# A graph-attention and feed-forward kernel on one core: the first of ten node tiles multiplied in plain float32, low parts made on GpSimd, edge counts and logit columns moved

## The chip, the cores and the metric

The kernel runs on one core of one Trainium2 chip. Its time is the device time of one execution in microseconds; the median of three runs before the change was 758.33 us (758.28 to 758.34). Five engines work side by side: TensorE (PE), VectorE (DVE), ScalarE (ACT), GpSimd (POOL) and SyncE (SP, which here only starts transfers). Each runs its own list of instructions in order and waits on semaphores that other engines raise.

## The reference, cut to what matters

There are 1250 nodes with 768 features and 21250 edges. Only the first matrix product of the first attention layer, its logits and the edge counts are touched by the change:

```
xn = layernorm(x)                       # 1250 x 768
h  = (xn @ W1.T).reshape(1250, 8, 128)  # 768 -> 1024
a_src = einsum('nhc,hc->nh', h, att_src)     # 8 logits a node
a_dst = einsum('nhc,hc->nh', h, att_dst)
e = leaky_relu(a_src[src] + a_dst[dst], 0.2) # per edge
alpha = softmax of e over the edges of one dst
out = relu(segment_sum(alpha * h[src], dst) + b1)
...   # a second attention layer of 1 head, a residual, a routed feed-forward block
```

## The kernel before, in words

All is float32. Where TensorE's fast form is used (`F32R`), a number is split in two: the high part is the value rounded to that form, the low part is the rest, and a product is the sum of three: high x high (part 0), high x low (part 1), low x high (part 2).

**Tiles.** The nodes are cut into NT = 10 tiles of 125. Phase 1 (up to about 167 us) makes h for every tile; the attention heads (L1085, L1104) and everything behind them follow and are not touched. `FUSED` is 8: tiles 0 to 7 get their 16 logits as 16 extra columns of the product (W1 widened from 1024 to 1040 columns by `watt1`), tiles 8 and 9 get them by separate products (`logit_products`).

**One tile in phase 1** goes DVE `statistics(t)`, POOL `scale_of(t)` (two ops on 125 x 1), ACT `normalise(t)` (xn), PE `turn(t)` (six transposes into banks 3 and 4), ACT `rows_turned(t)` (copies xT and xT_hi), DVE `rows_lower(t)` (xT_lo = xT - xT_hi, 128 x 750), PE `products(t)` (three parts over three pieces of columns, banks 6, 7 and 5, six k steps each: 54 products), ACT `features_out(t)` (three copies to h1st, raises `h1_out`), DVE `column_out(t)` (the 8 + 8 logit columns out of bank 5, raises `col_done`). `products(t + 1)` begins with waits for `h1_out` and `col_done` of tile t, since it writes the same banks. `logit_turn(t)` turns the 8 source logits into rows, which DVE `rows_of(t)` copies out; `turn(t + 2)` waits for that.

**Edge counts.** For each tile PE also builds a dense count matrix in banks 0 to 2 (`count_edges(t)`) as products of one-hot matrices that DVE compares out of the edge lists (`one_hots(t)`: five times hotr, 125 x 1500, and hotk, 125 x 750, float16, five pairs of buffers that PE must have read before DVE writes them again). ACT takes the logarithm (`log_counts`), DVE `mend(t)` fixes the empty entries, SP stores and loads it.

**W1.** Two transfers of 1.5 MB each bring W1 (`w1_sb`). ACT casts its six k slices to `w1_hi`, DVE subtracts to get `w1_lo` (which lies in the memory of `w1_sb`). 32 products with `w1n_sb` (L1046) and six transposes (L1052) give `watt1`, the 16 extra columns.

**What sets the order.** The lists are written by hand in each engine's block. Before, PE goes: turn(0), part 0 of tile 0 on banks 6 and 7, count(0), turn(1), parts 1 and 2 of tile 0, the 32 products, count(1), the six transposes, the third piece of tile 0, count(2); and then for i = 1 to 9: turn(i + 1), products(i), count(i + 2). DVE goes: the edge lists' preparation and statistics(0), one_hots(0), the six w1_lo, xT_lo of tile 0, one_hots(1), and then tile by tile.

Of the kernel before, what the change touches and what calls it, by code (L numbers as in the profile page):

```python
# [21 lines left out]
F32 = mybir.dt.float32  # L22
# [85 lines left out]
def gnn_ffn_kernel(nc, x, src_cols, dst_cols, dst_rows, W1, W1T, as1T, ad1T, b1c, W2, W2T, as2T, ad2T,  # L108
# [7 lines left out]
    with ctx:  # L116
# [21 lines left out]
        asc = [sb(f"asc{p}", [NP, H]) for p in range(2)]  # L138
# [99 lines left out]
        xT_lo_first = sb("xT_lo_first", [128, KD, NP], F32R, p1)  # L238
        h1st = [sb(f"h1st{p}", [NP, HC], F32, p1) for p in range(2)]
        rows1 = sb("rows1", [H, 2, N], F32, p1)  # L240
        tile_rows = [sb(f"tile_rows{p}", [2 * H, NP], F32, p1) for p in range(2)]
        p1.close()
# [78 lines left out]
        w1_in = [sem(f"w1_in{i}") for i in range(2)]  # L321
        ffn_in, bias_in, edges_in = sem("ffn_in"), sem("bias_in"), sem("edges_in")
        attz_set = sem("attz_set")
        wattp, watt_done = sem("wattp"), sem("watt_done")
        x_in = [sem(f"x_in{p}") for p in range(2)]
# [231 lines left out]
        def _(pool):  # L557
# [37 lines left out]
            pool.dma_start(row_d[:, :, 0:ROWN], rows1[:, :, 0:ROWN]).then_inc(rows_stored, 16)  # L595
            pool.wait_ge(rows_out, FUSED)
# [47 lines left out]
        def _(act):  # L644
# [3 lines left out]
            for k in range(0, KD, 3):  # L648
                act.dma_start(w1_sb[:, k:k + 3, 0:HC], W1T.rearrange("(k p) n -> p k n", p=128)[:, k:k + 3, :]
                              ).then_inc(w1_in[k // 3], 16)  # L650
# [8 lines left out]

            def rows_turned(t):  # L660
                p = t % 2
                act.wait_ge(xt_full, t + 1)
                freed(act, h1_full, t - 1)
# [43 lines left out]
            normalise(1)  # L707
            rows_turned(1)
            log_counts(0)
            normalise(2)  # L710
            log_counts(1)
            features_out(0)
            load_x(4)
            for i in range(1, NT):
                if i > 1:
                    features_out(i - 1)
                    if i + 3 < NT:
                        load_x(i + 3)
                if i + 1 < NT:
                    log_counts(i + 1)  # L720
# [3 lines left out]
                if i + 2 < NT:  # L724
                    normalise(i + 2)

# [184 lines left out]
        def _(pe):  # L911
# [50 lines left out]
            def logit_products(t):  # L962
# [3 lines left out]
                if j == 0:  # L966
                    pe.wait_ge(h1_out, FUSED)
                    pe.wait_ge(col_done, FUSED)
# [13 lines left out]
            def logit_turn(t):  # L982

                pe.wait_ge(col_done, t + 1)
                pe.wait_ge(xT_ready, t + 3)
                pe.transpose(bank[4][0:H, TURNED:TURNED + NP], asc[t % 2][:, :], ident[0:NP, 0:NP]
                             ).then_inc(rows_full, 1)

            def spread_last(j):
# [3 lines left out]
                if j == 0:  # L993
                    pe.wait_ge(col_done, FUSED)
                    pe.transpose(bank[3][0:NP, NP:2 * NP], asc[ROWT % 2][:, 0:1].to_broadcast([NP, NP]), ident[0:NP, 0:NP])
# [5 lines left out]
            def products(t, parts=(0, 1, 2), pieces=None):  # L1001
                freed(pe, h1_out, t)
                if t < FUSED:
                    freed(pe, col_done, t)


                low = xT_lo if t else [xT_lo_first]
                for part, (rows, weights) in enumerate(((xT_hi, w1_hi), (xT_hi, w1_lo), (low, w1_hi))):
                    if part not in parts:
                        continue  # L1010
                    if part == 2:
                        pe.wait_ge(xT_lo_done, t + 1)
                    for b, c0, c1 in pieces or (THIRDS if t < FUSED else HALVES):
                        for k in range(KD):
                            if t == 0 and b == 6 and part < 2:
# [8 lines left out]
                    if 0 < t <= FUSED and part == 1:  # L1024
# [5 lines left out]
                if t > 0 or pieces == THIRDS[2:]:  # L1030
                    mm.then_inc(h1_full, 1)

            spans_turned()
            turn(0)
            pe.wait_ge(xT_ready, 1)
            products(0, parts=(0,), pieces=THIRDS[:2])
# [3 lines left out]
            turn(1)  # L1040
            products(0, parts=(1, 2), pieces=THIRDS[:2])
            pe.wait_ge(w1n_in, 16)
            pe.wait_ge(attz_set, 3)
            for h in range(H):
# [3 lines left out]
            mm.then_inc(wattp, 1)  # L1048
            count_edges(1)
            pe.wait_ge(watt_done, 1)  # L1050
# [4 lines left out]
            pe.wait_ge(watt_done, 3)  # L1055
            products(0, pieces=THIRDS[2:])
            count_edges(2)
            for i in range(1, NT):
# [4 lines left out]
                products(i)  # L1063
                if i + 2 < NT:
                    count_edges(i + 2)
# [320 lines left out]
        def _(dve):  # L1386
# [37 lines left out]
            s.then_inc(span_step, 1)  # L1424
            dve.tensor_copy(srcf[:, :], srci[:, :])
# [7 lines left out]
            dve.wait_ge(span_turned, 1)  # L1433
            dve.tensor_reduce(vm[:, :], bank[2][0:2 * NW, 0:NS], mybir.AxisListType.X, ALU.max).then_inc(span_step, 1)
# [13 lines left out]
            statistics(0)  # L1448
# [74 lines left out]
            def column_out(t):  # L1523
                dve.wait_ge(h1_out, t + 1)
                freed(dve, rows_full, t - 1)
                dve.tensor_copy(asc[t % 2][:, :], bank[5][0:NP, LOGIT0:LOGIT0 + H])
                dve.tensor_scalar(nad1[:, :, t], bank[5][0:NP, LOGIT0 + H:LOGIT0 + 2 * H], SLOPE - 1.0, None, ALU.mult
                                  ).then_inc(col_done, 1)
# [14 lines left out]

            def rows_lower(t):
                p = t % 2
                dve.wait_ge(xT_ready, t + 1)
                low = xT_lo[p] if t else xT_lo_first
                dve.tensor_tensor(low[:, :, :], xT[p][:, :, :], xT_hi[p][:, :, :].bitcast(F32), ALU.subtract
                                  ).then_inc(xT_lo_done, 1)
# [61 lines left out]
            for i in range(FUSED):  # L1611
                if i > 0:
                    column_out(i - 1)
                    rows_lower(i)
                ahead = one_hots(i + 2, *ahead)
                if i > 0:
                    rows_of(i - 1)
                if i + 3 < NT:
                    statistics(i + 3)
                mend(i + 1)  # L1620
            column_out(FUSED - 1)
            logits_out(FUSED)
            rows_lower(FUSED)
# [3 lines left out]
            rows_lower(NT - 1)  # L1627
# [371 lines left out]
```

## Time and profile before

| | |
|---|---|
| median of 3 runs | 758.33 us (758.28 to 758.34) |
| the profiled execution's own time | 758.19 us |
| span of its profile | 756.4 us, so 1.79 us lie around the span |
| PE busy | 719.8 us (95%) |
| DVE busy | 541.2 us (72%) |
| ACT busy | 370.2 us (49%) |
| POOL busy | 77.4 us (10%) |

Busy time of one engine can overlap that of another. A row of the timeline gives start, duration, engine, line, operation, output and inputs; in brackets stands how long the engine had been idle before and what released it. The chain of waits is the work that ended last, followed back from the end. Ends of TensorE rows are modelled, and rows of one engine overlap slightly. The profile leaves out the buffer number in a name (`w_lo` is `w1_lo` in phase 1, `xT_hi` either of two buffers).

### The profile page before, as it was taken

How to read it: one execution, taken by the hardware profiler on the slowest of the kernel's cores; microseconds unless marked ns; L12 is line 12 of the kernel's file. 1: busy time of each engine (PE TensorE's matmuls, PEld its weight loads, DVE VectorE, ACT ScalarE, POOL GpSimd, SP SyncE). 2: the span in 40 equal slices, each digit the busy share in tenths (PEclk: the TensorE clock that was granted, in tenths of full speed). 3: DMA queues.
4: the chain of work that ended last, by engine and by line, in shares of the span. 5: the costliest groups of instructions: out<-in, count | busy, mean ns of one | idle time of the engine just before them, and what ended most of it. 6: DMA issues, size and time to landing. Idle time of an engine off the chain costs nothing.

```text
span 756.4 us, 12941 instructions
## 1 busy us (share of the span) xinstructions
PE 719.8 (95%) x4567; PEld 658.0 (87%) x4567; DVE 541.2 (72%) x983; ACT 370.2 (49%) x698; POOL 77.4 (10%) x94
## 2 busy tenths in 40 slices
PE   1879999988999999999999999999999999999988
PEld 1769999867899999999999999999988898888965
DVE  5999898588999999999999653325568452727241
ACT  3333344347789888888988852112322323222200
POOL 2011212000000000000000000000133230222210
PEclk9989999998999999999999999999999999999999
DMA  8326565568211312121160020001782534224001
GB/s 298 132 89 174 156 188 152 168 180 282 97 46 57 102 34 69 34 68 47 54 200 0 1 55 0 1 0 34 220 278 76 179 106 165 90 70 168 21 27 56
DMA packets 39772, 78.97 MB, mean 104 GB/s; under 512 B 4057, under 2 KB 25500, under 8 KB 38829
## 3 DMA queue, kind: packets, MB, share of 16 engines
q1 hardware_dynamic: 34057, 60.60, 26.6%
q10 hardware_dynamic: 4484, 13.82, 5.4%
q0 software_dynamic: 1184, 3.92, 1.8%
q8 instruction: 30, 0.49, 0.3%
q14 instruction: 17, 0.14, 0.1%
HBM read 63.04 MB, written 15.29 MB: 104 GB/s over the span
## 4 chain that ended last, share of the span: by engine, by line
PE 88%; DVE 6%; ACT 3%; issue 2%; DVEq 1%; POOL 0%; DMA 0%; SPq 0%; ACTq 0%; POOLq 0%
PE bank L1104 22%; PE bank L1244 13%; PE bank L1085 12%; PE bank L1173 11%; PE bank L1017 11%; PE bank L1319 5%; PE bank L1339 4%; PE bank L943 2%; PE bank L1225 1%; PE bank L1120 1%; DVE y L1826 1%; PE bank L958 1%; PE bank L1291 1%; ACT w_hi L706 1%; PE bank L1307 1%
## 5 line engine op out<-in xcount | busy, mean ns | idle before, releaser
L1104 PE MATMUL bank<-PT,h1s 125*128 125x250 f32 x800 | 175.8, 374 | 0.0
L1104 PEld LDWEIGHTS bank<-PT,h1s 125*128 125x128 f32 x800 | 148.6, 190 | 15.6
L1658 DVE SCALAR_TENSOR_TENSOR L<-asb,nadh 125x1250 f32<-125x1250 f32 x80 | 118.0, 1517 | 6.7 <-PE bank L1085 4.8
L747 ACT COPY PT<-bank 125x500 f32<-125x500 f32 x200 | 100.1, 596 | 40.1 <-PE bank L1085 40.1
L1666 DVE CUSTOM_DVE_ANT_0 L<-L,LC 125x1250 f32<-125x1250 f32 x80 | 113.4, 1456 | 0.0
L734 ACT ACTIVATE L<-L,nm 125x1250 f32<-125x1250 f32 x80 | 107.7, 1370 | 2.1 <-DVE nm L1670 2.1
L1085 PEld LDWEIGHTS bank<-ident,L 125*125 125x125 f32 x800 | 95.4, 192 | 7.6 <-ACT L L734 4.8
L1085 PE MATMUL bank<-ident,L 125*125 125x125 f32 x800 | 96.5, 277 | 4.9 <-ACT L L734 4.6
L1836 DVE TENSOR_TENSOR x2f<-bank,x2f 125x384 f32<-125x384 f32 x20 | 10.3, 551 | 58.6 <-PE bank L1339 58.6
L1503 DVE TENSOR_TENSOR hotr<-iota,r 125x1500 f16<-125x1500 f16 x50 | 46.8, 935 | 3.1 <-issue 3.1
L1017 PE MATMUL bank<-w_hi,xT_hi 128*125 128x352 f32 (+2 forms) x168 | 37.1, 371 | 8.2 <-ACT w_hi L706 4.1
L1244 PE MATMUL bank<-h_hi,PT_hi 125*125 125x384 f32 x200 | 43.3, 355 | 1.3 <-ACT PT_hi L844 1.3
L1017 PEld LDWEIGHTS bank<-w_hi,xT_hi 128*125 128x125 f32 x168 | 30.5, 208 | 12.0 <-issue 4.7
L1731 DVE COPY as2c<-bank 125x1 f32<-125x1 f32 x10 | 1.6, 159 | 54.4 <-ACT h_hi L810 54.4
L1339 PE MATMUL bank<-fc_sb,gT 128*125 128x384 f32 x120 | 40.2, 486 | 0.0
L1319 PE MATMUL bank<-yT,fc_sb 128*128 128x250 f32 x180 | 39.2, 375 | 0.7 <-ACT yT L850 0.7
L1244 PE MATMUL bank<-h_lo,PT_hi 125*125 125x384 f32 x200 | 39.5, 340 | 0.0
L1244 PEld LDWEIGHTS bank<-h_hi,PT_hi 125*125 125x125 f32 x200 | 33.8, 186 | 5.5 <-ACT PT_hi L844 3.3
L684 ACT COPY h1st<-bank 125x352 f32<-125x352 f32 (+2 forms) x28 | 11.2, 472 | 55.7 <-PE bank L1017 55.7
L1244 PE MATMUL bank<-h_hi,PT_lo 125*125 125x384 f32 x200 | 38.4, 338 | 0.0
L1319 PEld LDWEIGHTS bank<-yT,fc_sb 128*128 128x128 f32 x180 | 33.8, 189 | 5.0 <-ACT yT L850 0.9
L836 ACT ACTIVATE L<-L,nm 125x1250 f32<-125x1250 f32 x10 | 13.4, 1340 | 50.3 <-DVE nm L1800 50.2
(226 smaller groups left out, 1152.4 us busy)
## 6 DMA issues: line engine op xcount, KB each, us to landing
asb<-src_logit_rows SPq DMA_DIRECT2D x7, 1250.0 KB, 6.0
atom_w<-in_atom_inT SPq DMA_DIRECT2D x5, 1152.0 KB, 12.5
atom_w<-in_atom_outT SPq DMA_DIRECT2D x5, 1152.0 KB, 10.1
log_count_scratch<-LCw SPq DMA_DIRECT2D x10, 546.9 KB
LC<-log_count_scratch SPq DMA_DIRECT2D x10, 546.9 KB
LCt<-log_count_scratch SPq DMA_DIRECT2D x10, 546.9 KB
h_scratch<-h1st ACTq DMA_DIRECT2D x10, 448.0 KB
h1s<-h_scratch SPq DMA_DIRECT2D x7, 560.0 KB
```

What stands on the lines that cost most here:

```text
L734: e = act.activation(L[r][:, :], L[r][:, :], ACT.Exp, bias=nm[q][:, t:t + 1], scale=1.0, accum_out=den[q][:, t:t + 1])
L747: act.copy(PT[(k - lag) % 2][:, 2 * b:2 * b + 2, :], bank[TBANK[b]][0:NP, 0:2 * GW].rearrange("p (s n) -> p s n", s=2)).then_inc(tb_evac, 1)
L1017: mm = pe.matmul(bank[b][0:NP, 0:c1 - c0], rows[t % 2][:, k, :], weights[:, k, c0:c1], start=(part == 0 and k == 0), stop=(part == 2 and k ...
L1085: mm = pe.transpose(bank[TBANK[b]][0:NP, (2 * s + j) * NP:(2 * s + j + 1) * NP], L[(2 * (k - lag) + j) % 4][:, (2 * b + s) * NP:(2 * b + s ...
L1104: mm = pe.matmul(bank[2 + (k - lag) % 2][:, 0:GW], h1s[q][:, s, :], PT[(k - lag) % 2][:, s, :], start=(s == 0), stop=(s == NT - 1))
L1173: mm = pe.matmul(bank[2 * p + b][0:NP, 0:w], rows[p][:, k, :], weights[:, k, c0:c0 + w], start=(part == 0 and k == 0), stop=(part == 2 and ...
L1244: mm = pe.matmul(bank[2 + 2 * j + b][0:NP, 0:HALF], rows[:, s, j * NP:(j + 1) * NP], features[:, s, b * HALF:(b + 1) * HALF], start=(term ...
L1319: mm = pe.matmul(bank[6 + m // 2][:, (m % 2) * GW:(m % 2 + 1) * GW], fc1_sb[:, k, m * 128:(m + 1) * 128], yT[:, k, :, :].rearrange("p j n ...
L1339: mm = pe.matmul(bank[down_bank(i, j) + b][0:NP, 0:HALF], gT[:, m, j * NP:(j + 1) * NP], fc2_sb[:, m, b * HALF:(b + 1) * HALF], start=(m = ...
L1503: dve.tensor_tensor(hotr[w][:, :, :, :], iota2[:, 0:GW, :].unsqueeze(1).to_broadcast([CE, TRIP, GW, 2]), r16[:, ds(2 * pair, 2 * TRIP)].re ...
L1658: dve.scalar_tensor_tensor(L[r][:, :], asb[q][0:NP, 1, :], nadh[q][:, t:t + 1], asb[q][0:NP, 0, :], ALU.add, ALU.max).then_inc(stt_done, 1)
L1666: dve.tensor_tensor_reduce(out=L[r][:, :], in0=L[r][:, :], in1=LC[:, t, :], scale=1.0, scalar=-3e38, op0=ALU.add, op1=ALU.max, accum_out=m ...
```

## The change

Tile 0 is multiplied in plain float32 straight from W1 as its six slices land (`first_products`, one transfer a slice instead of one for three), so it needs neither high nor low parts; its 16 logit columns come from six small products (`first_columns`) and go out by DVE's `first_column_out`. The six `w1_lo` and the `xT_lo` of tiles 1 to 9 are made by POOL. On PE count(0) comes behind tile 0, count(1) and the pieces of tile 1 are interleaved with the making of `watt1`, and later counts follow the preceding tile: count(i + 1) stands behind products(i) or between its parts, where count(i + 2) stood behind it. ACT copies the 16 logit columns to `cols` as the last step of `features_out`, and raises `h1_out` after that; DVE only scales eight of them from `cols`. `logit_turn` moves from behind part 1 to behind part 0. DVE does statistics(0) ahead of the preparation of the edge lists.

```diff
@@ GpSimd @@
+            def rows_lower(t):
+                p = t % 2
+                pool.wait_ge(xT_ready, t + 1)
+                freed(pool, logit_full, t - FUSED + 1)
+                pool.tensor_tensor(xT_lo[p][:, :, :], xT[p][:, :, :], xT_hi[p][:, :, :].bitcast(F32), ALU.subtract
+                                   ).then_inc(xT_lo_done, 1)
-            for t in range(NT):
+            scale_of(0)
+            scale_of(1)
+            for k in range(KD):
+                pool.wait_ge(w1_hi_done, k + 1)
+                if k < KD - 1:
+                    pool.wait_ge(w1_used, k + 1)
+                else:
+                    pool.wait_ge(h1_full, 1)
+                pool.tensor_tensor(w1_lo[:, k, 0:HC], w1_sb[:, k, 0:HC], w1_hi[:, k, 0:HC].bitcast(F32),
+                                   ALU.subtract).then_inc(w1_lo_done, 1)
+            rows_lower(1)
+            for t in range(2, FUSED):
                 scale_of(t)
+                if t > 2:
+                    rows_lower(t - 1)
...
@@ ScalarE @@
+                if 0 < t < FUSED:
+                    freed(act, rows_full, t - 1)
+                    freed(act, col_done, t - 1)
+                    c = act.copy(cols[t % 2][:, :], bank[5][0:NP, LOGIT0:LOGIT0 + 2 * H])
                 c.then_inc(h1_out, 1)
...
             normalise(0)
-            rows_turned(0)
+            first_turned()
             for k in range(KD):
-                if k % 3 == 0:
-                    act.wait_ge(w1_in[k // 3], 16)
+                act.wait_ge(w1_in[k], 16)
                 act.copy(w1_hi[:, k, 0:HC], w1_sb[:, k, 0:HC]).then_inc(w1_hi_done, 1)
...
@@ TensorE @@
+            def first_products():
+                pe.wait_ge(xT_ready, 1)
+                for k in range(KD):
+                    pe.wait_ge(w1_in[k], 16)
+                    for b, c0, c1 in THIRDS:
+                        c1 = min(c1, HC)
+                        mm = pe.matmul(bank[b][0:NP, 0:c1 - c0], xT_first[:, k, :], w1_sb[:, k, c0:c1],
+                                       start=(k == 0), stop=(k == KD - 1))
+                    mm.then_inc(w1_used if k < KD - 1 else h1_full, 1)
...
+            products(1, parts=(2,), pieces=THIRDS[:2])
+            turn(2)
+            first_columns()
+            products(1, pieces=THIRDS[2:])
             count_edges(2)
-            for i in range(1, NT):
+            for i in range(2, NT):
                 if i == NT - 2:
                     logit_products(i)
                 if i < NT - 1:
                     turn(i + 1)
-                products(i)
-                if i + 2 < NT:
-                    count_edges(i + 2)
+                if i == NT - 2:
+                    count_edges(NT - 1)
+                if i < 4 or i >= NT - 2:
+                    products(i)
+                    if i < 4:
+                        count_edges(i + 1)
+                else:
+                    early = (0, 1) if i < 6 else (0,)
+                    products(i, parts=early)
+                    count_edges(i + 1)
+                    products(i, parts=range(len(early), 3))
@@ VectorE @@
             ahead = one_hots(0, *plan_of(0))
-            for k in range(KD):
-                dve.wait_ge(w1_hi_done, k + 1)
-                dve.tensor_tensor(w1_lo[:, k, 0:HC], w1_sb[:, k, 0:HC], w1_hi[:, k, 0:HC].bitcast(F32),
-                                  ALU.subtract).then_inc(w1_lo_done, 1)
-            rows_lower(0)
...
+            statistics(3)
+            first_column_out()
+            ahead = one_hots(2, *ahead)
+            mend(1)
+            for t in range(3, NT):
+                rows_of(t - 3)
+                if t + 1 < NT:
+                    statistics(t + 1)
+                ahead = one_hots(t, *ahead)
+                if t > 3:
+                    column_scaled(t - 3)
+                mend(t - 1)
```

Where the lists stand against each other, word for word. **POOL, after the two statistics of tiles 0 and 1**: before, its list goes straight from one tile's two small ops to the next.

```order
L584 TENSOR_TENSOR rstd1<-var1,powers 125x1 [waits stat_step]
L586 TENSOR_SCALAR nmr1<-mv1,rstd1 125x1 [waits rstd_ready]
L584 TENSOR_TENSOR rstd0<-var0,powers 125x1 [waits xn_ready,stat_step]
L586 TENSOR_SCALAR nmr0<-mv0,rstd0 125x1 [waits rstd_ready]
L584 TENSOR_TENSOR rstd1<-var1,powers 125x1 [waits xn_ready,stat_step]
```

After the change the six low parts of W1 and the first of x stand between them (`w1_used` is raised by each slice's float32 products, `w1_hi_done` by ACT's cast).

```order
L585 TENSOR_TENSOR rstd1<-var1,powers 125x1 [waits stat_step]
L587 TENSOR_SCALAR nmr1<-mv1,rstd1 125x1 [waits rstd_ready]
L606 TENSOR_TENSOR w1_lo<-w1_sb,w1_hi 128x1024 [waits w1_used,w1_hi_done] x5
L606 TENSOR_TENSOR w1_lo<-w1_sb,w1_hi 128x1024 [waits h1_full,w1_hi_done]
L594 TENSOR_TENSOR xT_lo1<-xT1,xT_hi1 128x750 [waits xT_ready]
L585 TENSOR_TENSOR rstd0<-var0,powers 125x1 [waits xn_ready,stat_step]
L587 TENSOR_SCALAR nmr0<-mv0,rstd0 125x1 [waits rstd_ready]
```

Seven wide ops have come in ahead of the statistics of tile 2, and one for each later tile. **PE, behind the transposes of tile 0** (banks 6, 7 and 5 hold the three pieces of columns): before, high parts on two pieces.

```order
L958 MATMUL bank4<-ident,xn0 128x125 x2
L1017 MATMUL bank6<-w1_hi,xT_hi0 125x352 [waits w1_hi_done,xT_ready]
L1017 MATMUL bank6<-w1_hi,xT_hi0 125x352 [waits w1_hi_done] x5
L1017 MATMUL bank7<-w1_hi,xT_hi0 125x352 x6
L925 TENSOR_LOAD plan [waits plan_ready,consts_made]
```

After, the first slice of W1 in all three pieces, then the next (rows for slices 2 to 5 left out), and count(0) behind the transposes of tile 1.

```order
L998 MATMUL bank4<-ident,xn0 128x125 x2
L1084 MATMUL bank6<-w1_sb,xT_first 125x352 [waits w1_in0,xT_ready]
L1084 MATMUL bank7<-w1_sb,xT_first 125x352
L1084 MATMUL bank5<-w1_sb,xT_first 125x320
L1084 MATMUL bank6<-w1_sb,xT_first 125x352 [waits w1_in1]
...
L998 MATMUL bank3<-ident,xn1 128x125 [waits xT_ready,xn_ready]
L998 MATMUL bank3<-ident,xn1 128x125 x3
L998 MATMUL bank4<-ident,xn1 128x125 x2
L965 TENSOR_LOAD plan [waits plan_ready,consts_made]
```

The whole of tile 0 now stands ahead of the first count, and nothing of it waits for `w1_hi` or `w1_lo`. **PE, from products(5) to products(6)**: before, count(7) stands between the last products of one tile and the transposes that lead to the next (its middle left out; L934 opens the banks, L948 closes them).

```order
L1017 MATMUL bank5<-w1_hi,xT_lo1 125x336 x6
...
L934 MATMUL bank0<-iota2,zeros16 125x16 [waits ln_done]
...
L948 MATMUL bank0<-iota2,zeros16 125x16
L958 MATMUL bank3<-ident,xn1 128x125 [waits rows_out,xT_ready,xn_ready]
L958 MATMUL bank3<-ident,xn1 128x125 x3
L958 MATMUL bank4<-ident,xn1 128x125 x2
L1017 MATMUL bank6<-w1_hi,xT_hi0 125x352 [waits col_done,h1_out]
```

After, only the six transposes stand there; the count has gone behind part 0 of the next tile.

```order
L1061 MATMUL bank5<-w1_hi,xT_lo1 125x336 x6
L998 MATMUL bank3<-ident,xn1 128x125 [waits rows_out,xT_ready,xn_ready]
L998 MATMUL bank3<-ident,xn1 128x125 x3
L998 MATMUL bank4<-ident,xn1 128x125 x2
L1061 MATMUL bank6<-w1_hi,xT_hi0 125x352 [waits h1_out,xT_ready]
L1061 MATMUL bank6<-w1_hi,xT_hi0 125x352 x5
L1061 MATMUL bank7<-w1_hi,xT_hi0 125x352 x6
L1061 MATMUL bank5<-w1_hi,xT_hi0 125x336 x6
L1028 MATMUL bank4<-ident,cols1 8x125 [waits xT_ready,h1_out]
L974 MATMUL bank0<-iota2,zeros16 125x16 [waits ln_done]
```

Between the end of products(5) and the wait for `h1_out` stand now six transposes where a count and six transposes stood. It is the same ahead of products(5) and products(7); ahead of `logit_products(8)`, which waits for `h1_out` too, count(9) stood and nothing stands now.

## Rows read from the trace of the kernel before

**Rows 1.** Page, part 4: the chain that ended last, share of the span by engine.

```profile
PE 88%; DVE 6%; ACT 3%; issue 2%; DVEq 1%; POOL 0%; DMA 0%; SPq 0%; ACTq 0%; POOLq 0%
```

**Rows 2.** Windows: length, busy us of PE, PEld, DVE, ACT, POOL; TensorE clock, DMA share.

```profile
25.00:45.00 20.00, 16.49 (x152) 13.41 (x150) 19.73 (x34) 5.50 (x11) 0.81 (x2) 1.00 0.05 12
45.00:66.00 21.00, 19.20 (x112) 18.31 (x113) 20.03 (x38) 5.36 (x12) 3.90 (x3) 0.84 0.45 133
...
79.00:154.00 75.00, 75.00 (x533) 71.71 (x532) 58.98 (x117) 29.47 (x64) 9.14 (x11) 1.00 0.63 177
```

**Rows 3.** Timeline of PE: start, duration, engine, line, operation, tiles, [idle before].

```profile
21.47 2.42 PE L1017 MATMUL bank<-w_hi,xT_hi 128*125 128x352 f32 x7 [0.29 <-ACT w_hi L706]
...
35.63 2.79 PE L1046 MATMUL bank<-w1n_sb,attz 128*16 128x192 f32 x64
...
55.65 4.47 PE L1017 MATMUL bank<-w_hi,xT_hi 128*125 128x352 f32 x18 [1.41 <-DVE nad L1527]
...
65.82 0.29 PE L934 MATMUL bank<-iota,zeros 125*125 125x16 f16 x3
...
68.84 0.84 PE L958 MATMUL bank<-ident,xn 125*128 125x125 f32 x6
69.44 3.10 PE L1017 MATMUL bank<-w_hi,xT_hi 128*125 128x352 f32 x18
...
78.19 0.29 PE L934 MATMUL bank<-iota,zeros 125*125 125x16 f16 x3
```

**Rows 4.** Timeline of DVE from 18 to 45 us.

```profile
18.63 0.94 DVE L1503 TENSOR_TENSOR hotr<-iota,r 125x1500 f16<-125x1500 f16 x1 [2.53 <-issue]
19.48 0.54 DVE L1507 TENSOR_TENSOR hotk<-iota,g 125x750 f16<-125x750 f16 x1
...
25.43 6.89 DVE L1587 TENSOR_TENSOR w_lo<-w_sb,w_hi 128x1024 fp32r<-128x1024 f32 x6
32.23 0.94 DVE L1548 TENSOR_TENSOR xT_lo_first<-xT,xT_hi 128x750 fp32r<-128x750 f32 x1
```

**Rows 5.** Timeline of the start, several engines.

```profile
4.34 0.95 ACTq L649 DMA_DIRECT2D w_sb<-in_W1T  x2
...
10.56 0.55 POOL L584 TENSOR_TENSOR rstd<-var,powers 125x1 f32<-125x1 f32 x1 [6.81 <-DVE var L1398]
...
12.61 1.51 PE L958 MATMUL bank<-ident,xn 125*128 125x125 f32 x6 [4.29 <-ACT xn L657]
...
14.64 0.38 ACT L665 COPY xT<-bank 128x250 f32<-128x250 f32 x1
```

**Rows 6.** Transfers issued from 0 to 30 us: count, KB each, median us to landing.

```profile
w_sb<-in_W1T ACTq DMA_DIRECT2D x2, 1536.0 KB, 9.5
```

**Rows 7.** Costliest groups, all of the program: PE products in plain float32.

```profile
L1104 PE MATMUL bank<-PT,h1s 125*128 125x250 f32 x800 | 175.8, 374 | 0.0
```

**Rows 8.** Groups of instructions on POOL: busy us, mean ns | idle before.

```profile
L612 POOL TENSOR_TENSOR x2f<-x,fc2b_sb 125x768 f32<-125x768 f32 x10 | 18.4, 1844 | 6.9 <-DMA out<-x2f 6.9
```

**Rows 9.** Timeline of POOL and DVE at two places, both engines.

```profile
53.89 1.45 DVE L1520 SCALAR_TENSOR_TENSOR LCw<-LCw 125x1250 f32<-125x1250 f32 x1
54.06 1.69 POOL L584 TENSOR_TENSOR rstd<-var,powers 125x1 f32<-125x1 f32 x1 [11.50 <-DVE var L1398]
...
567.53 2.03 POOL L606 TENSOR_TENSOR x<-x,b_sb 125x768 f32<-125x768 f32 x1
567.79 1.79 DVE L1782 TENSOR_SCALAR dn<-den 125x2 f32<-125x2 f32 x1
```

**Rows 10.** Timeline of PE and ACT from the end of products(7) into the heads.

```profile
140.35 1.14 ACT L684 COPY h1st<-bank 125x352 f32<-125x352 f32 x3 [5.37 <-PE bank L1017]
...
163.51 2.96 PE L1017 MATMUL bank<-w_hi,xT_lo 128*125 128x512 f32 x12
...
166.51 1.07 ACT L684 COPY h1st<-bank 125x512 f32<-125x512 f32 x2 [1.74 <-PE bank L1017]
...
173.79 2.46 PE L1085 MATMUL bank<-ident,L 125*125 125x125 f32 x10 [4.58 <-ACT L L734]
```

More of the change, by code:

```diff
@@ L241, in gnn_ffn_kernel @@
         tile_rows = [sb(f"tile_rows{p}", [2 * H, NP], F32, p1) for p in range(2)]
+        cols = [sb(f"cols{p}", [NP, 2 * H], F32, p1) for p in range(2)]
         p1.close()
@@ L320, in gnn_ffn_kernel @@
         att1_in, att_in, w1n_in, w2n_in, w2_in = (sem(n) for n in ("att1_in", "att_in", "w1n_in", "w2n_in", "w2_in"))
-        w1_in = [sem(f"w1_in{i}") for i in range(2)]
+        w1_in = [sem(f"w1_in{k}") for k in range(KD)]
         ffn_in, bias_in, edges_in = sem("ffn_in"), sem("bias_in"), sem("edges_in")
@@ L993, in spread_last @@
                 if j == 0:
-                    pe.wait_ge(col_done, FUSED)
-                    pe.transpose(bank[3][0:NP, NP:2 * NP], asc[ROWT % 2][:, 0:1].to_broadcast([NP, NP]), ident[0:NP, 0:NP])
+                    pe.wait_ge(h1_out, FUSED)
+                    pe.transpose(bank[3][0:NP, NP:2 * NP], cols[ROWT % 2][:, 0:1].to_broadcast([NP, NP]), ident[0:NP, 0:NP])
                 else:
@@ L1001, in products @@
             def products(t, parts=(0, 1, 2), pieces=None):
[L1002 to L1008, printed above, removed]
+                whole = pieces != THIRDS[:2]
+                pe.wait_ge(xT_ready, t + 1)
+                pe.wait_ge(h1_out, t)
+                if t == 1 and whole:
+                    pe.wait_ge(col_done, 1)
+                    pe.wait_ge(watt_done, 3)
+                for part, (rows, weights) in enumerate(((xT_hi, w1_hi), (xT_hi, w1_lo), (xT_lo, w1_hi))):
                     if part not in parts:
@@ L1023, in products @@
                                 spread_last(1)
-                    if 0 < t <= FUSED and part == 1:
+                    if t <= FUSED and part == 0 and whole:
                         logit_turn(t - 1)
@@ L1029, in products, with first_columns @@
                         spread_last(0)
-                if t > 0 or pieces == THIRDS[2:]:
+                if 2 in parts and whole:
                     mm.then_inc(h1_full, 1)
+            def first_products():
+                pe.wait_ge(xT_ready, 1)
+                for k in range(KD):
+                    pe.wait_ge(w1_in[k], 16)
[4 more added lines that the diff above has]
+                    mm.then_inc(w1_used if k < KD - 1 else h1_full, 1)
+            def first_columns():
+                pe.wait_ge(watt_done, 3)
+                for k in range(KD):
+                    mm = pe.matmul(bank[5][0:NP, LOGIT0:LOGIT0 + 2 * H], xT_first[:, k, :], watt1[:, k, :],
+                                   start=(k == 0), stop=(k == KD - 1))
+                mm.then_inc(first_logits, 1)
             spans_turned()
             turn(0)
-            pe.wait_ge(xT_ready, 1)
-            products(0, parts=(0,), pieces=THIRDS[:2])
+            first_products()
+            turn(1)
             pe.wait_ge(consts_made, 14)
@@ L1039, in _ @@
             count_edges(0)
-            turn(1)
-            products(0, parts=(1, 2), pieces=THIRDS[:2])
             pe.wait_ge(w1n_in, 16)
             pe.wait_ge(attz_set, 3)
+            pe.wait_ge(h1_out, 1)
             for h in range(H):
@@ L1048, in _ @@
             mm.then_inc(wattp, 1)
+            products(1, parts=(0,), pieces=THIRDS[:2])
             count_edges(1)
+            products(1, parts=(1,), pieces=THIRDS[:2])
             pe.wait_ge(watt_done, 1)
@@ L1054, in _ @@
             mm.then_inc(wattp, 1)
-            pe.wait_ge(watt_done, 3)
-            products(0, pieces=THIRDS[2:])
+            products(1, parts=(2,), pieces=THIRDS[:2])
+            turn(2)
+            first_columns()
+            products(1, pieces=THIRDS[2:])
             count_edges(2)
-            for i in range(1, NT):
+            for i in range(2, NT):
                 if i == NT - 2:
@@ L1542, in logits_out @@
                                   ).then_inc(logit_rows, 1)
[L1544 to L1549, printed above, removed]
             def logit_columns_out(t):
@@ L1610, in _ @@
                               ).then_inc(watt_done, 1)
[L1611 to L1621, printed above, removed]
+            statistics(3)
[10 more added lines that the diff above has]
+                mend(t - 1)
             logits_out(FUSED)
-            rows_lower(FUSED)
+            column_scaled(FUSED - 1)
             logit_columns_out(FUSED)
```

72 lines of the change are left out of this document (44 added, 28 removed).

## The prediction, made before the changed kernel ran

> **What bounds the kernel now.** I began with the chain that ended last [rows 1]: TensorE holds 88% of it, so a change in phase 1 is worth what it does to the end of PE's list there. That end passes on whole: PE's last products of tile 9 end at 163.51 + 2.96 = 166.47, ACT copies them out at 166.51, and the first head's products follow from 173.79 [rows 10]. Later code is unchanged, so I count the shift of PE's phase 1 and nothing else. The windows [rows 2] show two stretches. From 79 to 154 us PE is busy 75.00 of 75.00 and DVE 59.0: nothing but PE's own work counts there. From 25 to 66 DVE is busy 39.8 of 41 and PE has gaps: there DVE sets the pace, and PE's clock drops to 0.84 in the mean. The timelines give the lists themselves: DVE makes one_hots(0) from 18.63, then the six low parts of W1 (6.89 us) and xT_lo of tile 0 (0.94) [rows 4]; PE reaches a steady 12.4 us a tile, from 65.82 to 78.19 between openings of two counts, of which the transposes and 54 products take 68.84 to 78.2 and the count the first 3.0 [rows 3].
>
> The slack to win is therefore in DVE's first 45 us, where 7.8 us leave its list. What they cost elsewhere decides.
>
> **Part by part: the start.** The first statistics move ahead of small edge-list ops; POOL's rstd at 10.56 was behind them [rows 5]. I take 1.2 us for this, as an estimate between 0 and 2: ACT now issues six W1 transfers where it issued two in 0.95 us [rows 5], and its table load stands behind them. Tile 0's products need only the copies of xT, which ended at 14.64 + 0.38 [rows 5]; less 1.2, they start at 13.8. W1's halves land a median of 9.5 us behind an issue at 4.34 [rows 5, 6]; slices come in turn, and I count no wait.
>
> **Float32 products.** The heads do 400 such products of 250 columns, in two records each, in 175.8 us [rows 7]: 0.44 us each, 1.76 ns a column. Tile 0 has 6 x 1024 columns: 10.8 us. [...] All at half rate would be 21.6. I take 13.2, nearer the full rate, since PE has no wait inside these 18 products, and the unbroken rows at 69 us are at full rate: done at 27.0, bounds 24.6 and 35.4. The transposes of tile 1 (0.84) follow: 27.9. This part alone is no loss, as it runs while DVE makes one_hots(0).
>
> **Low parts on POOL.** No row shows POOL doing this. Its nearest is an addition of two 768-wide float32 tiles, 1844 ns [rows 8], 2.40 ns a column: 2.46 us for 1024 columns, 1.80 for 750, against DVE's 1.15 and 0.94 [rows 4]. Below, it could be as fast as DVE; above, I allow twice 2.46. The six and the first xT_lo are 16.6 us, and start when slice 0 is used and cast, about 17.4 (13.8 and three products at half rate). Alone that would end at 34.0, before PE wants them.
>
> But they run beside DVE's one_hots. The trace shows that the two engines can hold each other [rows 9]: POOL's rstd, 0.55 at 10.56 [rows 5], took 1.69 while DVE's two-input LCw ran, and ended 0.41 behind it; DVE's dn, a two-column op, took 1.79 from 567.79 and ended with POOL's addition (567.53 + 2.03). A DVE op with two inputs in SBUF held by POOL is not among the rows; I take it that hotr and hotk are held too, so the engines take turns, whole instruction by whole instruction. [...]
>
> Then each of the seven POOL ops lets in one DVE op, on average (0.85 + 0.46)/2 = 0.65 (from start to start) [rows 4]: 17.4 + 16.6 + 7 x 0.65 = 38.6. Three of the ten comparisons are left, 1.8: one_hots(0) ends at 40.4 instead of 25.2. Who goes first in a turn moves this by under 1 us, as all must pass.
>
> **From there** (steps without a row of their own, 0.2 to 0.5 each, are allowances). All of PE's list but tile 0 now stands behind count(0): done about 41. The 32 products (2.8) [rows 3]: 43.9. Part 0 of tile 1 on two pieces, 12 products of 0.17, some slow: 46.4. one_hots(1), started at 40.8, is there at 47.3, count(1) ends at 49.4. Part 1, the six transposes, part 2: 53.7; transposes of tile 2 and first_columns: 54.9; first_column_out: 55.3; the 18 last products (2.9): 58.2. DVE makes one_hots(2) only after first_column_out: 55.3 + 6.5, and 1.8 for being held by one xT_lo: 63.6. mend(1) is 1.45 [rows 9], rows_of(0) 0.5: 65.6, for which turn(3) waits; count(2) is done before that. turn(3) 0.7: 66.3. Products(2), 54 at 0.165 (from 69.44 to 78.2 [rows 3]) are 8.9: 75.2, and 1.3 for half clock after PE's wait (18 products took 4.47 at 55.65 and 3.10 at 69.44 [rows 3]): **76.5**. Before they ended at 78.2. But there count(3) was done, and here it is not: 3.0 more. Net so far +1.3.
>
> **The exposed copies.** Before, a count of 3.0 us stood behind every products(i), and ACT's three copies (1.14) [rows 10] went under it. For products(5), (6) and (7) now only six transposes (0.7) stand there, and `h1_out` also waits for the new copy of 16 columns (0.2) and PE's start (0.15): 1.14 + 0.35 - 0.7 = 0.8 each, 2.4. logit_products(8) has no cover at all: 1.5. The counts inside the products hide nothing that was open: in that stretch PE was busy throughout. Of DVE's column copies, less than 0.2 a tile goes; they were hidden under the count as well. Possible half clock after these waits: I take 1.3 once, bounds 0 and 4 x 1.3.
>
> POOL's xT_lo in steady state cost nothing: 1.8 once a tile in a period of 12.4; DVE, 9.8 busy of it (59.0 by 75 times 12.4) [rows 2], loses 0.9 of its own and gains at most 1.8 held. The second rows transfer, behind two xT_lo on POOL, feeds the heads' later tiles: nothing.
>
> **Sum.** +1.3 + 2.4 + 1.5 + 1.3 = +6.5, against the profiled execution's 758.19 (span 756.4 and 1.79 around it), 0.14 under the median: **about 765**; its own range, from the start's end and the half clock, is 761 to 769.
>
> **The rivals.**
>
> (a) *DVE's comparisons are not held by POOL, and POOL's ops run beside them at 2.46* (ends faster). one_hots(0) ends at 25.2, count(0) at 31, the 32 products at 33.8, part 0 at 35.8, count(1) at 38.8, low parts are there at 34, so part 2 ends at 43, turn(2) and first_columns at 44.3, the third piece at 47.4; first_column_out 44.6, one_hots(2) from there to 51.1, mend and rows_of 53, turn(3) 53.7, products(2) 62.6. That is 15.6 ahead of 78.2; less count(3) 3.0 and the exposed copies 3.9: -8.7, 749.5, with a loss of clock up to 753. For it: no row shows a two-input DVE op waiting for POOL. Against: POOL waits for such an op, and DVE for POOL in another. It decides if one_hots(0) ends before 33 or so: each microsecond it comes later costs one.
>
> (b) *Only POOL waits, DVE never.* DVE is nearly gapless from 18.6 to 33, so POOL gets one slice in before, and five slices and xT_lo (14.1) after 32.3: 46.4. Part 1 of tile 1 waits for that, against 38.8 in (a): products(1) end at 54, products(2) near 70: 7.6 us worse than (a), 757, or 758.5 with a loss of clock. No gain to speak of, of either sign.
>
> (c) *POOL is dearer*, its output being the rounded form, which no POOL row has: at twice the time, 16.6 more on the path of the main case, about 780. ACT's and DVE's rounding rows show no such price, so little chance.
>
> **Chances.** Main case 0.59; (a) 0.22; (b) 0.13; (c) 0.06. About 0.2% (1.5 us) is what a measurement can tell from no change. (a) is faster; (b) splits 0.05 faster, 0.05 same, 0.03 slower; the main case and (c) are slower: faster 0.27, same 0.05, slower 0.68. The range runs from 749.5, most of (a), to 769: it leaves out (c) and some of (a).
>
> **What would show it.** hotr from 18 to 38 us at about 2.5 to 3.3 us a piece where it was 0.94, each ending 0.85 behind a POOL w1_lo; POOL's w1_lo at 2.5 to 3.4; one_hots(0) done near 40; PE idle from 28 to 40, and again for some 5 us ahead of count(2) and turn(3); then idle of 0.8 ahead of products(5) to (7) put to ACT's h1st or cols, and 1.5 ahead of logit_products(8). Hotr at 0.94 beside running w1_lo makes (a) true; w1_lo stretched to 10 us or more makes (b). I am wrong also if the float32 products end beyond 33 us, or if POOL's op is far from 2.46.

## The result, and the profile after

The changed kernel takes 773.17 us (median of four, 771.58 to 773.99) against 758.31 (758.02 to 758.34): a ratio of 1.0194 with a 95% interval of 1.0177 to 1.0212. It is slower by 14.9 us, the way that was forecast, at more than twice the size and outside the range. The page of the profiled execution (its own time 773.99):

```profile
span 772.2 us, 12947 instructions
...
PE 727.8 (94%) x4561; PEld 656.2 (85%) x4561; DVE 550.1 (71%) x960; ACT 371.0 (48%) x703; POOL 111.0 (14%) x109
```

POOL is busy 34 us more. PE's last product of tile 9, which ended at 166.47 before [rows 10], ends at 178.81 + 2.96 = 181.77 (last row of PE below), so 15.3 of the 15.8 us in span arise in phase 1.

The timelines of DVE and POOL where [rows 4] had comparisons of 0.94 and 0.54 (start, duration, engine, line, operation):

```profile
18.56 0.94 DVE L1577 TENSOR_TENSOR hotr<-iota,r 125x1500 f16<-125x1500 f16 x1 [2.54 <-issue]
19.42 2.71 DVE L1581 TENSOR_TENSOR hotk<-iota,g 125x750 f16<-125x750 f16 x1
22.05 3.09 DVE L1577 TENSOR_TENSOR hotr<-iota,r 125x1500 f16<-125x1500 f16 x1
...
39.19 0.54 DVE L1581 TENSOR_TENSOR hotk<-iota,g 125x750 f16<-125x750 f16 x1
```

```profile
19.00 16.59 POOL L606 TENSOR_TENSOR w_lo<-w_sb,w_hi 128x1024 fp32r<-128x1024 f32 x6 [2.20 <-PE bank L1084]
35.55 2.46 POOL L594 TENSOR_TENSOR xT_lo<-xT,xT_hi 128x750 fp32r<-128x750 f32 x1
```

While POOL works on w1_lo, each comparison takes 2.7 to 3.1 us. one_hots(0) ends at 39.7, as forecast (40.4; it was 25.2).

The start, against [rows 5]: six issues take ACT 3.93 us, its table load comes behind them, and rstd(0), released by the small ACT op behind that load, runs at 10.54, no earlier than before.

```profile
4.12 3.93 ACTq L676 DMA_DIRECT2D w_sb<-in_W1T  x6
...
8.77 1.28 ACT L731 ACT_TABLE_LOAD   x1 [8.77 <-issue]
...
10.54 0.56 POOL L585 TENSOR_TENSOR rstd<-var,powers 125x1 f32<-125x1 f32 x1 [6.78 <-ACT nmr L731]
```

PE, against [rows 3, 10]: the float32 products, the 32 products, the opening of count(3), turn(4), the places at tiles 5, 6 and 8, and the end of phase 1 (L974 opens a count, L988 closes it):

```profile
15.07 13.48 PE L1084 MATMUL bank<-w_sb,xT_first 128*125 128x352 f32 x36 [0.94 <-ACT xT_first L689]
...
41.03 4.63 PE L1108 MATMUL bank<-w1n_sb,attz 128*16 128x192 f32 x64
...
79.19 0.29 PE L974 MATMUL bank<-iota,zeros 125*125 125x16 f16 x3
...
82.20 0.84 PE L998 MATMUL bank<-ident,xn 125*128 125x125 f32 x6
...
109.14 3.12 PE L1061 MATMUL bank<-w_hi,xT_hi 128*125 128x352 f32 x18 [0.75 <-ACT cols L721]
...
125.55 0.27 PE L1028 MATMUL bank<-ident,cols 125*8 125x125 f32 x1
126.95 0.34 PE L974 MATMUL bank<-iota,zeros 125*125 125x16 f16 x3 [1.12 <-issue]
...
130.89 0.21 PE L988 MATMUL bank<-iota,zeros 125*125 125x16 f16 x1
...
153.70 1.45 PE L1010 MATMUL bank<-xT,watt 128*16 128x125 f32 x12 [1.39 <-ACT cols L721]
...
178.81 2.96 PE L1061 MATMUL bank<-w_hi,xT_lo 128*125 128x512 f32 x12
```

Two things were not in the forecast. The 32 products take 4.63 where they took 2.79: the granted clock is 0.74 in the mean from 25 to 45 us (0.62 from 41 to 46), with PE waiting for comparisons between 30.5 and 38.5 (2.96 and 4.12 us of idle put to hotk). And count(7), which stands behind logit_turn, opens only after 1.12 us of idle put to issue (the profile shows nothing that is waited for). The next products start at 131.02, 5.2 us from the end of logit_turn, where 3.0 was enough for a count. Read the same way, counts 8 and 9 take 4.8 and 4.6, and count(5) takes 3.6.

### The profile page after: what moved, and what is told of

Read it like the earlier page. It is cut to its first block, busy times and chain, and to the rows that moved or that the text cites. A ratio compares the mean times of both kernels' runs of the same rounds, so it can differ in the third digit from the quotient of the medians.

```text
span 772.2 us, 12947 instructions
## 1 busy us (share of the span) xinstructions
PE 727.8 (94%) x4561; PEld 656.2 (85%) x4561; DVE 550.1 (71%) x960; ACT 371.0 (48%) x703; POOL 111.0 (14%) x109
## 4 chain that ended last, share of the span: by engine, by line
PE 87%; DVE 7%; issue 2%; ACT 2%; DVEq 1%; DMA 0%; POOL 0%; ACTq 0%; SPq 0%; POOLq 0%
PE bank L1178 22%; PE bank L1318 12%; PE bank L1159 11%; PE bank L1247 11%; PE bank L1061 10%; PE bank L1393 5%; PE bank L1413 4%; PE bank L983 3%; PE bank L1299 1%; DVE hotk L1581 1%; PE bank L1194 1%; DVE hotr L1577 1%; DVE y L1891 1%; PE bank L985 1%; PE bank L1365 1%
## 5 line engine op out<-in xcount | busy, mean ns | idle before, releaser
L1577 DVE TENSOR_TENSOR hotr<-iota,r 125x1500 f16<-125x1500 f16 x50 | 56.0, 1120 | 10.7 <-issue 8.5
L1581 DVE TENSOR_TENSOR hotk<-iota,g 125x750 f16<-125x750 f16 x50 | 39.9, 798 | 0.0
L983 PE MATMUL bank<-hotr,hotk 125*125 125x250 f16 x200 | 31.3, 284 | 8.9 <-DVE hotk L1581 8.6
## 6 DMA issues: line engine op xcount, KB each, us to landing
atom_w<-in_atom_inT SPq DMA_DIRECT2D x5, 1152.0 KB, 13.5
```

The source lines that it names most:

```text
L1577: dve.tensor_tensor(hotr[w][:, :, :, :], iota2[:, 0:GW, :].unsqueeze(1).to_broadcast([CE, TRIP, GW, 2]), r16[:, ds(2 * pair, 2 * TRIP)].re ...
```

## The experiments

The theory was: GpSimd and VectorE hold each other whole instruction by whole instruction (one_hots(0) 14.5 us later); ACT's copies lie bare ahead of tiles 5 to 7 (0.75 us each) and logit_products(8) (1.39); and the set-up of a count (register loads and the start of its loop, done by PE's own sequencer) lies bare too where it stands behind a late wait (1.12 us ahead of count(7)). The rival for the last was that the comparisons come late; for the first, that float32 products and the order of the list cost the time. Each time is compared with the kernel before, run beside it. Two experiments are compared with each other by medians; the ratios give such a difference up to 1.6 us larger or smaller, so finer ones are read from the traces alone.

**All low parts back on DVE**, the rest of the change kept:

```diff
             ahead = one_hots(0, *plan_of(0))
+            for k in range(KD):
+                dve.wait_ge(w1_hi_done, k + 1)
...
+                dve.tensor_tensor(w1_lo[:, k, 0:HC], w1_sb[:, k, 0:HC], w1_hi[:, k, 0:HC].bitcast(F32),
+                                   ALU.subtract).then_inc(w1_lo_done, 1)
...
                 ahead = one_hots(t, *ahead)
+                if t < FUSED:
+                    rows_lower(t)
```

> All low parts (six of W1, xT_lo of tiles 1 to 9) go back to DVE; the rest of the change stays. If the turns that GpSimd and VectorE take are what makes one_hots(0) end at 39.7, it ends at 25.3 now and count(0) near 31 instead of 41; DVE then has 7 us of its own subtractions ahead of one_hots(1), so products(2) end some 10 to 13 us earlier than 79.2, and the run takes 760 to 763. If the float32 products and the list's order are what costs, one_hots(0) ends early and the time stays at 770 or more. If the slow counts 7, 8 and 9 (4.6 to 5.2 us where 3.0 was) come from comparisons made late by GpSimd, they are 3.0 again and the run takes 755 to 757; if they come from the order of PE's list they stay slow.

763.98 us, ratio 1.0083 (1.0066 to 1.0100). PE's timeline, the end of count(0) and the openings of counts 3 and 8:

```profile
30.62 0.17 PE L965 MATMUL bank<-iota,zeros 125*125 125x16 f16 x1
...
67.10 0.29 PE L951 MATMUL bank<-iota,zeros 125*125 125x16 f16 x3
...
131.12 0.34 PE L951 MATMUL bank<-iota,zeros 125*125 125x16 f16 x3 [1.75 <-issue]
```

Products(2) end 12.1 us earlier (67.1 against 79.2): the turns were the cost of the start. Between the two profiled executions 11.8 us of it are left; between the medians 9.2, as the profiled one here was the fastest of its four and the changed kernel's the slowest; where the others lost the rest no trace shows. Count(8) still opens after 1.75 us of issue idle, and counts 7 and 8 still last 4.0 from opening to closing row, with no low part on GpSimd to hold a comparison. The rival on late comparisons falls for these; in the changed kernel, too, one_hots(8) is done at 139.7 and count(8) opens at 142.27. It holds for count(5): there a hotk is held by xT_lo (2.16 for 0.54), the last one ends at 103.48 and PE's last group starts at 103.53. With the low parts on DVE count(5) takes 3.0.

**Counts behind products(i)**, never inside (log_counts moved accordingly):

```diff
-                if i < 4 or i >= NT - 2:
-                    products(i)
...
+                products(i)
+                if i < NT - 2:
                     count_edges(i + 1)
```

> Count(i+1) always stands behind products(i) for i = 2 to 7, never inside; ACT takes the logarithm accordingly. If the copies exposed ahead of products(5) to (7) (0.75 each) and logit_products(8) (1.4) and the bare set-up of counts 7 and 8 (2.2 and 1.9) are due to the place of the counts, all of it goes, 7.7 us: 765 to 766. If only the copies are due to it and the slow counts come from late comparisons, 3.6 us go: 769 to 770.

765.98 us, 1.0115 (1.0094 to 1.0135): 7.2 of the 7.7 that were expected. Count(7) on PE, opening and closing, lasts 3.0 again, and no wait for ACT is left ahead of tiles 5 to 7; count(9), now close behind count(8), takes 5.7, with PE waiting for hotk.

```profile
128.94 0.29 PE L974 MATMUL bank<-iota,zeros 125*125 125x16 f16 x3
...
131.94 0.17 PE L988 MATMUL bank<-iota,zeros 125*125 125x16 f16 x1
```

**logit_turn back behind part 1**, nothing else:

```diff
-                    if t <= FUSED and part == 0 and whole:
+                    if t <= FUSED and part == 1 and whole:
                         logit_turn(t - 1)
```

> logit_turn goes back from behind part 0 to behind part 1; nothing else. If its wait for the next tile's xT, standing directly ahead of count(7) and count(8), is what lays bare the set-up of their loops (1.1 us of idle put to issue, and groups of 0.63 instead of 0.57), both counts are near 3.0 again and the run takes 769 to 770 (4 us less). If the counts are slow since they stand inside the products at all, or since comparisons come late, it stays at 773.

770.18 us, 1.0154 (1.0132 to 1.0177): 3.0 of the 4 expected. The idle ahead of count(7) is gone and it lasts 3.8, not 3.0:

```profile
125.31 0.29 PE L974 MATMUL bank<-iota,zeros 125*125 125x16 f16 x3
...
129.06 0.21 PE L988 MATMUL bank<-iota,zeros 125*125 125x16 f16 x1
```

So logit_turn's place is most of it. The other 0.4 to 0.8 us at counts 7 and 8 is not settled: standing inside the products alone does not cost it, as count(6) stands there too and takes 3.0.

**The two register loads of counts 5 to 9 moved ahead** (two words of the plan, for the count's loop), logit_turn left where the change has it:

```diff
             for i in range(2, NT):
+                held = count_setup(i + 1) if 4 <= i < NT - 1 else None
...
-                    count_edges(i + 1)
+                    count_edges(i + 1, held)
```

> The changed kernel, with one thing moved on PE: for counts 5 to 9 the two register loads of the plan, which stood at the head of each count, stand ahead of the preceding transposes (for count(9) ahead of logit_products(8)); logit_turn's place and everything else stay. If the idle of 1.1 us ahead of count(7) and of 0.7 ahead of count(8), put to issue, is the two loads done by PE's own sequencer behind logit_turn's wait, most of it goes (idle below 0.4 us), and the run takes 771 to 772; the groups inside the count stay at 0.63. If the idle is the loop's start or the fetching of its code, it stays near 1.1 and so does the time, 773.

769.28 us, 1.0156 (1.0138 to 1.0175). The turn and the opening of count(7) on PE:

```profile
124.38 0.27 PE L1032 MATMUL bank<-ident,cols 125*8 125x125 f32 x1 [0.26 <-ACT xT_hi L700]
124.48 0.29 PE L978 MATMUL bank<-iota,zeros 125*125 125x16 f16 x3
```

The idle ahead of counts 7, 8 and 9 (1.12, 0.74, 0.39) is gone, and 0.94 us have come up ahead of turn(5), behind the moved loads. It was the two loads. The gain of 3.9 by the medians is 2.9 by the ratios (the kernel before took 757.94 beside it), more than the 1 to 2 expected. In the trace the edit is worth 2.3 us: 3.8 at counts 7 to 9, less 1.5 before them, where the loads stand now. Another 3.1 us had come up before turn(4), where PE had more of its clock (1.00 in turn(3) and products(2), where the changed kernel had 0.84); the edit does not explain that.

**W1 in two transfers:**

```diff
-            for k in range(KD):
-                act.dma_start(w1_sb[:, k, 0:HC], W1T[k * 128:(k + 1) * 128, :]).then_inc(w1_in[k], 16)
+            for k in range(0, KD, 3):
+                act.dma_start(w1_sb[:, k:k + 3, 0:HC], W1T.rearrange("(k p) n -> p k n", p=128)[:, k:k + 3, :]
+                              ).then_inc(w1_in[k // 3], 16)
```

> W1 comes in two transfers again, not six; the float32 products wait for the halves. Issuing six took ACT 3.93 us where two took 0.95, and its table load, for which the first rstd waits, came 2.9 us later. If that is what held the start, rstd runs at 8.3 instead of 10.5, the float32 products start at 12.7 to 14 instead of 15.1 and all that hangs on them comes 1 to 2.4 us earlier: 771 to 772. If W1's second half then lands too late for the fourth slice, or one_hots(0) hangs on DVE's own start at 18.6 and not on GpSimd's, nothing is gained: 773.

774.02 us, 1.0215 (1.0195 to 1.0235): nothing gained. rstd runs at 8.0, the float32 products start at 13.1, and turn(7) comes 3.0 us earlier than in the changed kernel; then it is lost at counts 7 and 8. The opening of count(7), and the windows of these counts (busy us of PE, PEld, DVE, ACT, POOL; granted clock):

```profile
124.48 0.34 PE L975 MATMUL bank<-iota,zeros 125*125 125x16 f16 x3 [1.15 <-issue]
```

```profile
122.00:130.00 8.00, 6.45 (x38) 5.68 (x38) 7.21 (x13) 2.07 (x5) 3.69 (x2) 0.79 0.35 114
139.00:147.00 8.00, 6.33 (x39) 5.70 (x38) 3.82 (x7) 1.24 (x3) 0.82 (x1) 0.79 0.60 175
```

Idle of 1.15 and 1.57 us was followed by groups of five products in 1.04 us where the changed kernel took 0.63, and the granted clock is 0.79 in both windows. In the changed kernel it is 1.00 at these counts (124 to 132 and 140 to 148 us).

**Counts behind, logit_turn behind part 1, two transfers**, low parts still on GpSimd (the three edits above together):

> All low parts stay on GpSimd; counts behind products(i), logit_turn behind part 1, W1 in two transfers. The kernel with two transfers reached turn(7) 3.0 us earlier than the changed one and lost it again at counts 7 and 8, where PE stood idle for their set-up and then ran at a granted clock of 0.79. If that is so, the earlier start is kept once these counts are covered: 766 less 3, and less 1.2 for logit_turn's wait ahead of part 1 of tile 3: 761 to 763. If the early start was lost for another reason, 765 to 766 as with the counts behind alone.

764.39 us, 1.0073 (1.0052 to 1.0093): 1.6 under the counts behind alone by the medians, 3.2 by the ratios, so the times do not tell it from the 3 to 4 expected. The traces do: phase 1 ends 1.2 earlier. What was gained is kept through counts 7 and 8 (turn(8) is 2.5 us earlier than with the counts behind alone: 1.2 from the start, and 1.3 as logit_turn no longer waits in products(3)), and 1.3 of it is lost at count(9):

```profile
145.83 0.31 PE L975 MATMUL bank<-iota,zeros 125*125 125x16 f16 x3 [1.60 <-issue]
```

Three of its five groups behind that idle take 1.03 to 1.04, with a granted clock of 0.68 from 145.8 to 151.

**The same, with GpSimd waiting for one_hots(0):**

```diff
+            pool.wait_ge(hot_ready[SUB - 1], 1)
             for k in range(KD):
                 pool.wait_ge(w1_hi_done, k + 1)
```

> As the kernel with all low parts on GpSimd, counts behind products(i), logit_turn behind part 1 and two transfers (764.4); GpSimd now also waits with W1's low parts until one_hots(0) is made. If the two engines take turns whole instruction by whole instruction, the same ten comparisons and seven GpSimd ops now meet in one_hots(1): one_hots(0) ends at 25, count(0) at 31 instead of 39.4, one_hots(1) at 42 to 44 instead of 45.7, and W1's low parts at 42; part 1 of tile 1 starts near 45 instead of 48.5: 761 to 762. If GpSimd gets nothing while DVE's comparisons run one behind the other, part 1 waits for the low parts until 50 or later, and the time is 765 or more.

763.85 us, 1.0074 (1.0053 to 1.0095), the same time as without the wait. The DVE and POOL timelines:

```profile
25.34 2.43 DVE L1656 COPY attz<-att 128x8 f32<-128x8 f32 x2
...
46.21 0.54 DVE L1577 TENSOR_TENSOR hotk<-iota,g 125x750 f16<-125x750 f16 x1
```

```profile
25.25 16.05 POOL L607 TENSOR_TENSOR w_lo<-w_sb,w_hi 128x1024 fp32r<-128x1024 f32 x6 [8.52 <-DVE hotk L1577]
```

The hold has moved from one_hots(0) to one_hots(1), which ends at 46.7 (45.8 without the wait). I had expected 42 to 44: I had not counted that the first of the two small attz copies (0.24 for both before) is held as well, so that it and not a comparison uses the first turn.

**The combined kernel**: tile 0 in float32, low parts on DVE, counts behind, logit_turn behind part 1.

> Tile 0 in float32 stays; all low parts on DVE, counts behind products(i), logit_turn behind part 1. If the three causes found so far (turns of GpSimd and VectorE, uncovered copies, bare set-up of the counts) are all there is, the start is that of the kernel with the low parts on DVE (products(2) end at 67 where they ended at 78.2 before) and the steady stretch that of before at 12.4 us a tile; one count (3.0) is still to come, and count(9) may stand bare for up to 2.6: 750 to 753, faster than both kernels. If tile 0 in float32 or the later counts cost something of their own, it stays at 756 or more.

753.21 us, 0.9942 (0.9922 to 0.9962): faster than both. Count(3) opens at 68.62, 9.6 us ahead of the opening that stood there before (78.19 [rows 3]); less one count to come and about 1 for a slower count(9), that leaves 5.5, and the span is 5.2 shorter. From 71.5 to 134, in windows, PE has no gap and 12.4 us a tile:

```profile
68.62 0.29 PE L951 MATMUL bank<-iota,zeros 125*125 125x16 f16 x3
```

```profile
71.50:134.00 62.50, 62.50 (x456) 61.99 (x455) 54.03 (x98) 26.34 (x61) 7.83 (x10) 1.00 0.62 182
```

**The combined kernel with two transfers:**

> As the combined kernel, with W1 in two transfers. If one_hots(0), which DVE starts at 18.6 whatever W1 does, sets the start, the earlier table load gives nothing but an earlier landing of the untransposed W1, for which the 32 products seem to wait (32.3 where the count ended at 30.8): 1 to 1.5 us less than the combined kernel at most, 749 to 752. If PE's start counts, 2.4 less.

753.94 us, 0.9939 (0.9915 to 0.9962): nothing. DVE's own start of one_hots(0), 18.4 in both, sets the pace: the 32 products, behind DVE's w1_lo and attz, start at 32.34 (32.35 in the combined kernel).

**The combined kernel with xT_lo left on GpSimd**, only W1's low parts on DVE:

> As the combined kernel, but xT_lo of tiles 1 to 9 stays on GpSimd; only W1's six low parts are on DVE. If xT_lo on GpSimd is hidden in the steady tiles, as predicted, only the one that meets one_hots(2) shows (DVE held 1.3, its own 0.9 saved): within 1 us of the combined kernel, 750 to 754. If each xT_lo that holds a comparison delays a count, up to 1 us a tile: 757 to 760.

757.56 us, 0.9985 (0.9971 to 1.0000), 4.3 more than the combined kernel (3.3 by the ratios). The steady tiles do not cost it: from the close of count(3) to that of count(8) it is 62.1 us in both. The first xT_lo does, on DVE and POOL:

```profile
26.05 6.90 DVE L1647 TENSOR_TENSOR w_lo<-w_sb,w_hi 128x1024 fp32r<-128x1024 f32 x6
...
32.86 1.82 DVE L1654 COPY attz<-att 128x8 f32<-128x8 f32 x2
```

```profile
30.25 4.33 POOL L594 TENSOR_TENSOR xT_lo<-xT,xT_hi 128x750 fp32r<-128x750 f32 x1 [12.76 <-ACT xT_hi L692]
```

GpSimd waits out DVE's run of w1_lo, which takes no longer than before (6.89 [rows 4]), then holds attz. Here the two engines did not take turns: rival (b) of the prediction has its like in this pair of instructions. That and the held first hotr of one_hots(2), and in this run a start of DVE 0.85 later, make turn(3) 2.4 later; the rest comes up at count(9), which ends 4.1 later. There PE stands idle for 0.79 us put to issue, which no run settles, and a hotk is held by xT_lo once more (2.12 for 0.54).

## Why the prediction was wrong in size

By its own steps, in the profiled execution, PE's phase 1 ends 15.3 us later:

| step | forecast | measured |
|---|---|---|
| up to turn(4), with one count still to come | +1.3 | 82.20 - (78.19 + 3.02) [rows 3] + 3.0 = +4.0 |
| copies bare ahead of products(5) to (7) and logit_products(8) | +3.9 | 3 x 0.75 + 1.39 = +3.6 |
| loss of clock behind these | +1.3 | 0 (granted clock 1.00 from 107 to 165 us) |
| counts 7, 8, 9 behind late waits, against 3.0 each | 0 | 2.2 + 1.8 + 1.6 = +5.6 |
| count(5), its last comparison late | 0 | +0.6 |
| the rest, not taken apart | 0 | +1.5 |

**Right.** The mechanism of the main case: comparisons held for one GpSimd op each, one_hots(0) at 39.7 (40.4), the float32 products 13.5 (13.2), GpSimd's seven ops done at 38.0 (38.6). That the last two came out so close is luck in part: GpSimd started 1.6 later than forecast and was cheaper, since two ops and two comparisons take 5.6 us, so an op is 2.2, not 2.46. The trace now has the pair of kinds that [rows 9] lacked, a comparison with two inputs in SBUF beside GpSimd's w1_lo: hotk 2.71 for 0.54, hotr 3.09 for 0.94. No run shows the half rate that the 13.2 and the 17.4 of the sum allow for in tile 0's products: the granted clock over their 13.48 us was 1.00 (15.07 to 28.5), and 1.00 too from 21 to 24 us in the kernel before, where a product took 346 ns against 172 at 69 us. Who goes first within a turn was not tested; moving the whole meeting from one_hots(0) to one_hots(1) left the time as it was. xT_lo is free in the steady tiles where the counts stand behind the products (62.1 us from count(3) to count(8) with it on either engine), but it was not in the changed kernel at count(5), nor for the first tiles.

**Wrong, the step on the counts.** "The counts inside the products hide nothing that was open: in that stretch PE was busy throughout." What stood before a count was hidden work of PE's own sequencer. In the kernel before, its two register loads for count(3) start at 75.4 and 76.0, its first loop instruction at 76.7, all while the 18 products from 75.26 run, and the count opens at 78.19 without idle. In the changed kernel those for count(7) start at 125.6, 126.3 and 127.0, and the count opens at 126.95, after 1.12 us of idle. The change put counts 7 and 8 behind a transposition (logit_turn) that waits for the next tile's xT, and count(9) behind turn(9). ACT's last copy of that xT ends at 125.39 and 140.71, when only 0.3 and 0.7 us of part 0 were left, and both counts open 1.56 us behind it. Moving the turn back, moving the counts back, and moving the loads each showed it. This step is the largest part of the miss, +5.6 us where the sum had nothing.

**Wrong, the term of the start.** The start came out 2.7 us later than forecast (+4.0 for +1.3). I took 1.2 us for the earlier statistics, and it was 0, as ACT's six issues took 3.9 us and held the table load (at 8.77, for 5.86 before); but the cheaper GpSimd op had made that up by the end of count(0), 41.1 for the forecast 41. The 2.7 us arose behind it: the lower clock in the 32 products (granted 0.62 from 41 to 46 us, +1.8) was not in the sum, though I named PE's idle from 28 to 40, and turn(2) with first_columns took 2.0 (55.32 to 57.34) where I had allowed 1.2.

**The rivals.** (a) and (b) fell with the first held hotk; (c) fell, GpSimd being cheaper than the estimate.

## What to carry to other kernels

Work moved to an idle engine was not free here, as that engine and the one that it relieved held each other: ask which instructions of the two run at the same time, and count each held one as long as what holds it and itself (hotk 2.71: 2.17 of GpSimd's and its own 0.54). A late wait placed ahead of a count laid bare its register loads on PE's own sequencer (1.12 us of idle ahead of count(7), none with the wait behind part 1 or the loads ahead of it); put such a wait ahead of products, or the loads ahead of the wait. What a stage hides is seen only by what stood ahead of it: before a count is moved, list the waits that it covers.

## What was not expected of the hardware

Two more small DVE instructions, each with one tensor as input, took longer beside a GpSimd op, as dn had [rows 9]. With GpSimd waiting for one_hots(0), the first attz copy, at 25.34 beside w1_lo, took 2.35, and the two together 2.43, where they took 0.24 in the kernel before and 0.23 in the changed one. In the changed kernel, the nad scaling of eight columns (L1605) at 127.38 took 1.77 and ended at 129.15, beside the xT_lo that ran from 125.47 to 129.12; at 116.14, with no GpSimd op beside it, the same scaling took 0.16. Turns were not always taken: in the changed kernel two GpSimd ops and two comparisons passed in 5.6 us beside one_hots(0), but beside DVE's w1_lo the xT_lo that began at 30.25 took 4.33 (1.80 at 165.57 in the changed kernel), so it came through only when their run had ended at 32.95. And part of a fast start was lost with the clock: 1.15 to 1.6 us of idle ahead of a count were followed by 3 to 4 us in which a group took up to 1.04 us for 0.63, in two kernels (two transfers, granted clock 0.79; counts behind with two transfers, 0.68), and not in the changed one, with 0.7 to 1.1 us at the same places, nor ahead of count(8) in the kernel with all low parts on DVE, with 1.75 (granted clock 1.00 in both). What decides was not settled, nor why the same set-up lies bare for 0.74 us ahead of count(8) in one kernel and 1.57 or 1.75 in others.
